# Cross-attention and gate kernel: last group's even steps split by VectorE from PSUM, with a new order of the first products and of the loads

## The chip, the cores and the metric

The kernel runs on one core of a Trainium2 chip. The metric is the device time in microseconds (us) of one execution, as the median of three runs. TensorE multiplies matrices, ScalarE (ACT) computes exponentials and casts, VectorE (DVE) and GpSimd (POOL) do elementwise work, SyncE (SP) issues loads and stores. GpSimd works on SBUF only; the others also on PSUM.

## The reference

```python
x = x + attention(layernorm(x), ctx_768)      # 8 heads of 64, x 1024 x 128, ctx 6404 x 96
x = x + ffn(layernorm(x))
# attention: q = x Wq, k = ctx Wk, v = ctx Wv, softmax(q k^T / 8) v, then Wo, + bo
# ffn: c = sig(x wf' + c0 uf' + bf) c0 + sig(x wi' + c0 ui' + bi) tanh(x wc' + c0 uc' + bc)
#      h = tanh(x wo' + c uo' + bo)      (one step: one token)
```

## The kernel before

All inputs are fp32, and nearly every product is made from bf16 pairs: a value is kept as a high part (its bf16 rounding) and a low part (what is left), and a product is high x high + low x high + high x low. So each value costs a cast and a subtraction.

**Front.** The context (51 tiles of 128 keys) is loaded, turned on TensorE (`context_turned`, C0 to C6), split, and multiplied into V (`v_products`, 26 pairs of tiles, V0 to V25), into the keys of head 0 (K0 to K3) and, with the normalised and turned x (X0, X1), into queries (Q0, Q1). The maxima of the first group (M0 to M25) are taken here too. All these results pass through a ring of four PSUM bank pairs in the order of the list RING. For each, ScalarE writes the high part. The low part is VectorE's, but for 20 of the V pairs: ScalarE copies these to the SBUF tensor `prob` as fp32 and GpSimd subtracts (`v_low`); the list BY_DVE names the V pairs of VectorE. Each engine's order is written out by hand. GpSimd also does half of the layer norm of x, and the two parts of Wo.

**Groups.** There are 16 groups (8 heads x 2 halves of 512 queries), each of 26 steps (two key tiles each, the last one), in 13 blocks of two steps. In a block, TensorE makes the maxima of the next group (two pairs into bank pair `mx`, reduced by VectorE), the scores of two steps (bank pairs sc[0], sc[1]) and the products with V of the block before. The shift by the row's maximum is added by a product (line 777), or, for odd steps from the third on, ScalarE writes it into the banks ahead of the scores (a seeded step, line 1157), which saves TensorE that product. ScalarE writes the exponential to `prob` (line 1139), whose upper half-words are the high part; GpSimd subtracts to get `prob_lo` (line 504). Small work of the group before (division, heads turned, output product with Wo, queries and keys of the next head) is fixed to blocks of the group.

**Last group.** It has no next group, so no maxima. In five even steps (list COPIED: blocks 0, 2, 4, 8, 10) ScalarE makes the exponential twice, into `prob` and into the free `mx`, and VectorE does the low part from `mx` (line 1494); the odd steps after these aren't seeded. GpSimd does the other 21. The layer norm and the turning of half 0's result for the gates lie in the blocks RESIDUAL_AT to LOW_AT on VectorE. After the last block come the first gates, the last products with V and the work of half 1.

In both kernels a step's scores wait until their banks are free:

```python
if step >= 2:
    pe.wait_ge(p_ready, step - 1)
unshifted(step)
shifted(step)
```

Of the kernel before, what the change touches and what calls it, by code (L numbers as in the profile page):

```python
# [60 lines left out]
ROWS_AT, RESIDUAL_AT = Y_AT + 1, Y_AT + 2  # L61
ROOT_AT, NORM_AT, TURNED_AT, KEPT_AT, LOW_AT = range(RESIDUAL_AT + 3, BLOCKS)
# [33 lines left out]
def is_seeded(step):  # L96

    g, s = step // STEPS, step % STEPS
    return s > 1 and s % 2 == 1 and (g < GROUPS_OF_QUERIES - 1 or s // 2 - 1 not in COPIED)

# [6 lines left out]
def is_copied(step):  # L107

    g, s = step // STEPS, step % STEPS
    return g == GROUPS_OF_QUERIES - 1 and s % 2 == 0 and s // 2 in COPIED  # L110


def copied_to(step):

    return len([n for n in range(step + 1) if is_copied(n)])
# [16 lines left out]
def full(what, n):  # L132

    return RING.index(f"{what}{n}") + 1
# [7 lines left out]
def by_pool(i):  # L142

    return len([n for n in range(i) if n not in BY_DVE])

# [25 lines left out]
def build(nc, x, ctx_768, Wq, Wk, Wv, Wo, xbo, wf, uf, bf, wi, ui, bi, wc, uc, bc, wo, uo, fbo, in_c, out):  # L171
    stack = ExitStack()
    with stack:
# [90 lines left out]
        heads_bank = [bank, scb[1]]  # L264
# [45 lines left out]
        lo_dve = sem("lo_dve")  # L310
        pv_done = sem("pv_done")
# [52 lines left out]
        def _(sp):  # L364
            keys = ctx_768[0, 0:WHOLE * P].rearrange("(p t) c -> p t c", p=P)
            for n in range(2):
# [43 lines left out]
        def _(pool):  # L410
# [66 lines left out]
            for i in range(1, 5):  # L477
                v_low(i)
# [6 lines left out]
            for i in range(5, 8):  # L485
                v_low(i)
# [1126 lines left out]
```

## Time and profile before

| | |
|---|---|
| median of 3 runs | 908.01 us (907.53 to 908.22) |
| profiled execution | 908.24 us, its span 905.6 us |
| TensorE busy | 878.1 us (97%) |
| GpSimd busy | 820.5 us (91%) |
| ScalarE busy | 707.2 us (78%) |
| VectorE busy | 605.0 us (67%) |

The span goes from the first to the last instruction in the trace; the rest of the execution's time lies around it. Matmuls are pipelined, and their ends are modelled, so TensorE's busy time is not time at its peak. PE is TensorE's matmuls, PEld its loads of weights.

### The profile page before, as it was taken

Reading aid. Unit: us, or ns where it says so; the run is one execution under the profiler, and the core shown is the slowest. Engines: PE = TensorE matmul, PEld = TensorE weight load, DVE = VectorE, ACT = ScalarE, POOL = GpSimd, SP = SyncE. Lnnn points to the kernel's source line nnn. Section 1 sums busy time; section 2 is a strip of 40 time slices with the busy share of each in tenths; the row PEclk is TensorE's granted clock in tenths of the full one; section 3 lists DMA queues with packets and bytes.
Section 4 is the critical chain, followed back from the end, with each engine's and each line's share of the span. In section 5 each row is a group of like instructions: output and inputs, shape, how many; then the busy total and the mean of one; then the engine's idle time right before and its main releaser. Section 6 shows DMA issues by size and latency. Waiting matters only on the chain.

```text
span 905.6 us, 31540 instructions
## 1 busy us (share of the span) xinstructions
PE 878.1 (97%) x14435; PEld 536.9 (59%) x14468; DVE 605.0 (67%) x648; ACT 707.2 (78%) x803; POOL 820.5 (91%) x465
## 2 busy tenths in 40 slices
PE   6998999999999999999999999999999999999997
PEld 4334566666666665666566666666566666666655
DVE  5886767676766667676766667676666767676434
ACT  6988878787887878787787878787787778787874
POOL 6899998999899988999899988999999998999794
PEclk9999999999999999999999999999999999999999
DMA  8000000000000000000000000000000000000000
GB/s 216 0 1 3 2 2 3 2 2 2 3 2 2 3 3 2 2 3 2 3 2 2 2 3 3 3 2 3 2 2 3 3 2 3 25 3 3 2 2 24
DMA packets 8364, 7.93 MB, mean 9 GB/s; under 512 B 1512, under 2 KB 7272, under 8 KB 8232
## 3 DMA queue, kind: packets, MB, share of 16 engines
q1 hardware_dynamic: 7784, 4.94, 2.2%
q8 instruction: 113, 1.85, 0.8%
q10 hardware_dynamic: 448, 0.98, 0.4%
q14 instruction: 19, 0.16, 0.1%
HBM read 5.39 MB, written 0.52 MB: 7 GB/s over the span
## 4 chain that ended last, share of the span: by engine, by line
PE 71%; POOL 17%; DVE 6%; ACT 4%; issue 2%; DMA 1%; ACTq 0%; POOLq 0%
PE sc L749 21%; POOL prob_lo L504 15%; PE accs L794 10%; PE mx L595 9%; PE accs L796 8%; PE accs L799 8%; PE sc L777 4%; DVE part_max L1342 4%; PE accs L579 2%; ACT prob L1139 2%; PE accs L581 1%; PE accs L583 1%; POOL V L457 1%; DVE o_norm L1444 1%; DMA V<-in_ctx_dram 1%
## 5 line engine op out<-in xcount | busy, mean ns | idle before, releaser
L504 POOL TENSOR_TENSOR prob_lo<-prob 128x1024 bf16<-128x1024 f32 (+1 forms) x411 | 753.7, 1863 | 59.9 <-ACT prob L1139 57.5
L1342 DVE TENSOR_REDUCE part_max<-mx 128x1 f32<-128x1024 f32 x368 | 450.1, 1223 | 221.5 <-PE mx L595 221.1
L1139 ACT ACTIVATE prob<-sc 128x1024 f32<-128x1024 f32 (+1 forms) x416 | 396.8, 1006 | 132.4 <-PE sc L777 132.4
L794 PE MATMUL accs<-V,prob 128*128 128x65 bf16 x3264 | 306.1, 193 | 7.2 <-POOL prob_lo L504 5.1
L796 PE MATMUL accs<-V,prob 128*128 128x64 bf16 x3264 | 304.1, 194 | 0.0
L794 PEld LDWEIGHTS accs<-V,prob 128*128 128x128 bf16 x3264 | 228.2, 98 | 62.5 <-issue 34.5
L749 PE MATMUL sc<-q_hi,K 64*128 64x512 bf16 (+1 forms) x1664 | 244.4, 372 | 0.9 <-DVE part_max L1342 0.9
L796 PEld LDWEIGHTS accs<-V,prob 128*128 128x128 bf16 x3264 | 232.2, 97 | 0.2
L799 PE MATMUL accs<-V,prob_lo 128*128 128x65 bf16 x3264 | 231.2, 193 | 0.0
L1157 ACT CAST sc<-shift 128x1024 f32<-128x1024 bf16 (+1 forms) x187 | 183.3, 980 | 5.9
L749 PE MATMUL sc<-q_lo,K 64*128 64x512 bf16 (+1 forms) x832 | 156.2, 372 | 0.0
L799 PEld LDWEIGHTS accs<-V,prob_lo 128*128 128x128 bf16 x3264 | 154.3, 97 | 0.0
L595 PE MATMUL mx<-K,q_hi 64*128 64x512 bf16 (+1 forms) x860 | 150.4, 358 | 2.8 <-DVE part_max L1342 1.3
L749 PEld LDWEIGHTS sc<-q_hi,K 64*128 64x128 bf16 x1664 | 79.6, 94 | 72.1 <-DVE part_max L1342 1.0
L595 PEld LDWEIGHTS mx<-K,q_hi 64*128 64x128 bf16 x860 | 40.1, 93 | 99.1 <-DVE part_max L1342 63.3
L777 PE MATMUL sc<-shift,ones 64*128 64x512 bf16 x458 | 86.8, 376 | 0.7 <-ACT shift L1149 0.7
L749 PEld LDWEIGHTS sc<-q_lo,K 64*128 64x128 bf16 x832 | 40.6, 94 | 47.5
L457 POOL TENSOR_TENSOR V<-prob,V 128x1024 bf16<-128x1024 f32 x20 | 41.0, 2082 | 1.0 <-ACT prob L1073 1.0
L777 PEld LDWEIGHTS sc<-shift,ones 64*128 64x128 bf16 x458 | 22.3, 94 | 29.1 <-ACT shift L1149 4.1
L1057 ACT CAST K<-accs 128x512 bf16<-128x512 f32 (+1 forms) x49 | 27.1, 554 | 14.1 <-PE accs L583 14.1
L1343 DVE TENSOR_REDUCE part_max<-mx 128x2 f32<-128x528 f32 x31 | 22.0, 709 | 19.0 <-PE mx L595 19.0
L1297 DVE TENSOR_TENSOR K<-accs,K 128x512 bf16<-128x512 f32 (+1 forms) x49 | 31.5, 643 | 0.0
(245 smaller groups left out, 509.9 us busy)
## 6 DMA issues: line engine op xcount, KB each, us to landing
V<-in_ctx_dram SPq DMA_DIRECT2D x3, 384.0 KB, 7.5
V<-in_ctx_dram ACTq DMA_DIRECT2D x2, 384.0 KB, 6.1
V<-in_x_dram SPq DMA_DIRECT2D x2, 256.0 KB, 7.8
K<-in_L_xattn_Wo_dram SPq DMA_DIRECT2D x2, 256.0 KB, 8.8
ctx_lo<-in_x_dram SPq DMA_DIRECT2D x1, 512.0 KB, 4.3
V<-in_ctx_dram SPq DMA_DIRECT2D x3, 96.0 KB, 2.7
V<-in_L_xattn_Wq_dram SPq DMA_DIRECT2D x1, 256.0 KB, 7.1
out_dram<-xnT_lo SPq DMA_DIRECT2D x1, 256.0 KB, 2.3
```

The lines of the kernel that those rows point to most:

```text
L457: pool.tensor_tensor(V4[:, t:t + 2, :, DH + 1:VW], prob[:, s:s + 2, :].rearrange("p a (h c) -> p a h c", h=HEADS), V4[:, t:t + 2, :, 0:DH] ...
L504: pool.tensor_tensor(prob_lo[:, s, :], prob[:, s, :], prob_hi[:, s, :], ALU.subtract).then_inc(lo_pool, 1)
L595: m = pe.matmul(b[:, a, i * n:(i + 1) * n], q_hi[rows, h % 2, q:q + P], K[rows, h % 2, 0, k:k + n], start=i == 0, stop=True, skip_group_ch ...
L749: m = pe.matmul(sc[step % 2][:, a, 0:n], K[half_rows(a), par, part, s * P:(s + 1) * P], q[half_rows(a), par, at:at + n], start=start, stop ...
L777: m = pe.matmul(sc[step % 2][:, a, :], ones[half_rows(a), :], shift[half_rows(a), g % 2, :], start=False, stop=step % 2 == 0, skip_group_c ...
L794: pe.matmul(acc4[:, qt, :], hi, V[:, off:off + DH + 1], start=t == 0 and qt == 0, stop=False, skip_group_check=True)
L796: pe.matmul(acc4[:, qt, 0:DH], hi, V[:, off + DH + 1:off + VW], start=False, stop=False, skip_group_check=True)
L799: m = pe.matmul(acc4[:, qt, :], prob_lo[:, at, qt * P:(qt + 1) * P], V[:, off:off + DH + 1], start=False, stop=True, skip_group_check=True)
L1139: act.activation(p, sc[step % 2][:, :, 0:score_columns(step)], ACT.Exp, scale=SCALE).then_inc(p_ready, 1)
L1157: act.copy(sc[step % 2][:, :, 0:n], rows).then_inc(seeded, 1)
L1297: dve.tensor_tensor(K[:, h % 2, 1, a:b], bank[:, 0:b - a], K[:, h % 2, 0, a:b], ALU.subtract).then_inc(bank_free, 1)
L1342: return dve.tensor_reduce(part_max[:, qts[0], piece:piece + 1], b[:, :, :], AX.XY, ALU.max)
```

## The change

It has three parts.

1. **Last group.** All 13 even steps are split by VectorE. Their scores go into sc[0] and `mx` in turn, ScalarE makes the exponential in place in these banks, once, and VectorE writes both parts: a copy to the high part, then a subtraction. All odd steps from the third on are seeded. GpSimd keeps the odd steps. An even step's scores wait for VectorE's subtraction two even steps earlier. VectorE's squares and the sum of squares of the layer norm of half 0 go to the two blocks after that of the residual (SQUARE_AT). Behind the last block the gates 0 and 2 take other banks, and gate 2 goes ahead of both last products with V.
2. **Front.** A new RING, a new BY_DVE, and new orders on the four engines. GpSimd does the two parts of Wo and two more V pairs between centring and inverse root of the second half. TensorE multiplies an identity with 512 columns as a filler 4 times before the first context, and once ahead of each of the next two.
3. **Loads.** The context loads that ScalarE issued are issued by SyncE, the first two as one transfer each in place of two halves. Queries are numbered so that a partition's four rows of x (and of the output) stand side by side in DRAM, 2 KB in place of four times 512 B.

```diff
-COPIED = [0, 2, 4, 8, 10]
-BY_DVE = [11, 13, 18, 20, 24, len(V_TILES) - 1]
-RING = ("C0 C1 C2 V0 K0 C3 C4 X0 C5 V1 C6 K1 Q0 V2 V25 V3 M0 V4 M1 M2 V5 M3 M4 V6 M5 V7 M6 M7 V8 M8 M9 V9 M10 V10 M11 "
-        "M12 V11 V12 M13 K2 V13 X1 V24 V14 M14 V15 M15 V16 M16 M17 V17 M18 Q1 K3 V18 M19 V19 M20 V20 V21 M21 V22 "
+BY_DVE = [2, 3, 4, 16, 17, len(V_TILES) - 1]
+RING = ("C0 C1 C2 V0 K0 C3 C4 V1 X0 V2 K1 Q0 C5 V3 C6 V4 V5 M0 V6 M1 M2 V7 M3 V8 M4 V9 M5 M6 V10 M7 M8 V11 M9 X1 K2 "
+        "V12 M10 V13 M11 M12 V14 M13 V25 V24 M14 Q1 V15 M15 V16 V17 V18 M16 V19 M17 M18 V20 M19 K3 V21 M20 M21 V22 "
         "M22 V23 M23 M24 M25").split()
...
+def is_split(step):
+
+    return step // STEPS == GROUPS_OF_QUERIES - 1 and step % 2 == 0
...
+        def banks_of(step):
+
+            return mx if is_split(step) and step % STEPS % 4 == 2 else sc[step % 2]
...
             for n in range(2):
-                sp.dma_start(ctx_raw[0:DH, n * FIRST:(n + 1) * FIRST, :],
-                             keys[0:DH, n * FIRST:(n + 1) * FIRST, :]).then_inc(load_first[n], 16)
+                sp.dma_start(ctx_raw[:, n * FIRST:(n + 1) * FIRST, :],
+                             keys[:, n * FIRST:(n + 1) * FIRST, :]).then_inc(load_first[n], 16)
             sp.dma_start(Wv_raw, Wv).then_inc(load_wv, 16)
+            sp.dma_start(ctx_raw[:, CT:2 * CT, :], keys[:, CT:2 * CT, :]).then_inc(load_ctx[1], 16)
             sp.dma_start(Wk_raw, Wk).then_inc(load_wk, 16)
-            sp.dma_start(x_raw[:, 0:QT, :], x[0].rearrange("(n p) d -> p n d", p=P)[:, 0:QT, :]).then_inc(load_x[0], 16)
+            sp.dma_start(ctx_raw[:, 2 * CT:3 * CT, :], keys[:, 2 * CT:3 * CT, :]).then_inc(load_ctx[2], 16)
+            sp.dma_start(x_raw[:, 0:QT, :], rows_in[:, 0, :, :]).then_inc(load_x[0], 16)
...
             v_low(0)
+            v_low(1)
             centre(1, ln_step2)
-            square(1, ln_step2)
-            inverse_root(QT, 2 * QT, ln_step2, 0)
-            normalise(1, ln_step2)
-            for i in range(1, 5):
-                v_low(i)
...
             pool.tensor_copy(Wo_hi[:, :], Wo_raw).then_inc(wo_hi, 1)
-            for i in range(5, 8):
-                v_low(i)
             pool.wait_ge(wo_hi, 1)
             pool.tensor_tensor(Wo_lo[:, :], Wo_raw, Wo_hi[:, :], ALU.subtract).then_inc(wo_lo, 1)
...
+            square(1, ln_step2)
+            v_low(5)
+            v_low(6)
+            inverse_root(QT, 2 * QT, ln_step2, 0)
...
+            keep_busy(free_bank, 4)
             context_turned(0)
+            keep_busy(free_bank, 1)
             context_turned(1)
+            keep_busy(free_bank, 1)
             context_turned(2)
...
-                if step >= 2:
+                if is_split(step) and step % STEPS >= 4:
+                    pe.wait_ge(lo_dve, split_to(step) - 2)
+                elif is_split(step) and step % STEPS == 2:
+                    pe.wait_ge(mx_taken, PAIRS * (GROUPS_OF_QUERIES - 1))
+                elif step >= 2:
                     pe.wait_ge(p_ready, step - 1)
...
+            pe.wait_ge(lo_dve, BLOCKS - 1)
             pe.wait_ge(xn2_kept, 2)
-            gate(0, 0, mxb[0])
+            gate(0, 0, bank)
             gate(0, 1, mxb[1])
+            gate(0, 2, mxb[0])
             p_times_v(N_STEPS - 2)
-            pe.wait_ge(p_ready, N_STEPS - 1)
-            gate(0, 2, scb[0])
             p_times_v(N_STEPS - 1)
...
-                if is_copied(step):
-                    if copied_to(step) == 1:
-                        act.wait_ge(mx_taken, PAIRS * (GROUPS_OF_QUERIES - 1))
-                    else:
-                        act.wait_ge(lo_dve, copied_to(step) - 1)
-                    act.activation(mx[:, :, :], sc[step % 2][:, :, :], ACT.Exp, scale=SCALE)
+                if is_split(step):
+                    b = banks_of(step)[:, :, :]
+                    act.activation(b, b, ACT.Exp, scale=SCALE).then_inc(p_ready, 1)
+                    return
...
-                if is_copied(2 * block_n):
-                    copied_low(2 * block_n)
+                if is_split(2 * block_n):
+                    split(2 * block_n)
+                if final and b == SQUARE_AT:
+                    layer_norm_square(xc, sq2[0], 0, QT, x1_step, 1)
+                if final and b == SQUARE_AT + 1:
+                    layer_norm_var(sq2[0], 0, QT, x1_step, 1)
...
+            def split(step):
                 s = slots(step)
                 dve.wait_ge(p_ready, step + 1)
-                dve.tensor_tensor(prob_lo[:, s, :], mx[:, :, :], prob_hi[:, s, :], ALU.subtract).then_inc(lo_dve, 1)
+                dve.tensor_copy(prob_hi[:, s, :], banks_of(step)[:, :, :]).then_inc(hi_dve, 1)
+                dve.wait_ge(hi_dve, split_to(step))
+                dve.tensor_tensor(prob_lo[:, s, :], banks_of(step)[:, :, :], prob_hi[:, s, :],
+                                  ALU.subtract).then_inc(lo_dve, 1)
```

## Rows read from the trace of the kernel before

**Rows 1.** The page: span, and busy us of each engine.
```profile
span 905.6 us, 31540 instructions
PE 878.1 (97%) x14435; PEld 536.9 (59%) x14468; DVE 605.0 (67%) x648; ACT 707.2 (78%) x803; POOL 820.5 (91%) x465
```

**Rows 2.** Windows: stretch, length, busy of PE, PEld, DVE, ACT, POOL, clock, DMA.
```profile
5.80:73.20 67.40, 60.66 (x332) 26.39 (x334) 54.47 (x57) 57.50 (x65) 58.31 (x38) 1.00 0.25 60
73.20:837.60 764.40, 755.74 (x13157) 470.52 (x13183) 521.80 (x540) 601.80 (x677) 712.22 (x389) 1.00 0.01 3
837.60:888.90 51.30, 48.23 (x867) 31.04 (x867) 19.00 (x20) 41.14 (x47) 43.68 (x25) 1.00 0.01 2
888.90:905.60 16.70, 12.07 (x83) 7.94 (x81) 9.16 (x30) 5.51 (x14) 4.28 (x5) 1.00 0.11 31
```

**Rows 3.** The chain of waits from 800 us on: start, us, what.
```profile
806.88 29.67 POOL prob_lo L504 x16
...
837.73 0.75 PE sc L749 x6
...
841.77 5.61 POOL prob_lo L504 x3
...
856.36 10.21 POOL prob_lo L504 x5
...
888.81 0.66 PE sc L965 x6
```

**Rows 4.** The same chain: a block with maxima, and one of the last group.
```profile
83.19 0.32 PE mx L595 x2
...
86.97 0.32 PE mx L595 x2
...
848.58 0.75 PE sc L749 x6
...
852.04 0.38 PE accs L833
```

**Rows 5.** GpSimd's timeline in the front; in brackets the idle time before.
```profile
10.94 1.04 POOL L440 TENSOR_TENSOR V<-V,stat 128x512 f32<-128x512 f32 x1 [0.89 <-DVE stat L1250]
...
20.33 1.04 POOL L440 TENSOR_TENSOR V<-V,stat 128x512 f32<-128x512 f32 x1 [0.86 <-DVE stat L1250]
...
26.36 1.01 POOL L415 TENSOR_TENSOR stat<-stat 128x4 f32<-128x4 f32 x1 [3.88 <-DVE stat L1265]
...
66.99 6.11 POOL L457 TENSOR_TENSOR V<-prob,V 128x1024 bf16<-128x1024 f32 x3 [0.99 <-ACT prob L1073]
74.31 11.15 POOL L504 TENSOR_TENSOR prob_lo<-prob 128x1024 bf16<-128x1024 f32 x6 [1.20 <-ACT prob L1139]
```

**Rows 6.** TensorE's timeline (two context turns), and the DMA view (x).
```profile
8.12 1.94 PE L552 MATMUL sc<-ident,V 128*96 128x128 f32 x8 [1.56 <-DMA V<-in_ctx_dram]
...
14.40 1.08 PE L552 MATMUL sc<-ident,V 128*96 128x128 f32 x8
...
V<-in_x_dram SPq DMA_DIRECT2D x1, 256.0 KB, 6.9
```

**Rows 7.** Groups of instructions, GpSimd, 5.8 to 73.2: busy us, mean ns.
```profile
L457 POOL TENSOR_TENSOR V<-prob,V 128x1024 bf16<-128x1024 f32 x20 | 41.0, 2082 | 1.0 <-ACT prob L1073 1.0
```

**Rows 8.** Groups of instructions, VectorE, in the last group.
```profile
L1494 DVE TENSOR_TENSOR prob_lo<-mx,prob 128x1024 bf16<-128x1024 f32 x5 | 6.1, 1225 | 21.3 <-ACT prob L1139 21.3
L1255 DVE TENSOR_TENSOR ctx_lo<-ctx_lo,stat 128x512 f32<-128x512 f32 x1 | 2.3, 2340 | 0.0
...
L1500 DVE TENSOR_TENSOR ctx_lo<-accs,ctx_lo 128x512 f32<-128x512 f32 x1 | 0.7, 681 | 0.0
```

**Rows 9.** Groups of instructions, ScalarE and GpSimd, in the last group.
```profile
L1157 ACT CAST sc<-shift 128x1024 f32<-128x1024 bf16 x6 | 6.1, 1017 | 0.2
L1135 ACT ACTIVATE mx<-sc 128x1024 f32<-128x1024 f32 x5 | 5.0, 1009 | 3.7 <-PE sc L777 3.7
...
L504 POOL TENSOR_TENSOR prob_lo<-prob 128x1024 bf16<-128x1024 f32 x21 | 40.6, 1955 | 7.6 <-ACT prob L1139 7.6
```

More of the change, by code:

```diff
@@ L96, in is_seeded, with split_to @@
 def is_seeded(step):
-    g, s = step // STEPS, step % STEPS
-    return s > 1 and s % 2 == 1 and (g < GROUPS_OF_QUERIES - 1 or s // 2 - 1 not in COPIED)
+    s = step % STEPS
+    return s > 1 and s % 2 == 1
 def seeds_to(step):
     return len([n for n in range(step + 1) if is_seeded(n)])
[L107 to L115, printed above, removed]
+def is_split(step):
+    return step // STEPS == GROUPS_OF_QUERIES - 1 and step % 2 == 0
+def split_to(step):
+    return len([n for n in range(step + 1) if is_split(n)])
 def queries_of(r):
@@ L142, in by_pool @@
 def by_pool(i):
-    return len([n for n in range(i) if n not in BY_DVE])
+    order = [int(u[1:]) for u in RING if u[0] == "V" and int(u[1:]) not in BY_DVE]
+    return order.index(i) if i in order else len(order)
 def bank_order():
@@ L493, in _ @@
                 pool.tensor_tensor(gsum[:, w, :], gate_raw[:, 3 + w, :], cbc, ALU.mult).then_inc(gate_sum, 1)
-            for i in range(10, len(V_TILES)):
-                if i == 13:
-                    pool.wait_ge(ring_full, full("X", 1))
-                    pool.memset(V4[:, 30:WHOLE, :, DH], 1.0).then_inc(ones_ready, 1)
-                if i not in BY_DVE:
-                    v_low(i)
+            v_low(7)
+            normalise(1, ln_step2)
+            pool.wait_ge(ring_full, full("C", GROUPS - 1))
+            pool.memset(V4[:, 0:10, :, DH], 1.0).then_inc(ones_ready, 1)
+            v_low(8)
+            v_low(9)
+            pool.wait_ge(ring_full, full("X", 1))
+            pool.wait_ge(pool_w, 3)
+            pool.wait_ge(ln_step2, LN_STEPS)
+            pool.memset(V4[:, 30:WHOLE, :, DH], 1.0).then_inc(ones_ready, 1)
+            v_low(10)
+            v_low(11)
+            v_low(12)
+            v_low(13)
+            v_low(14)
+            v_low(24)
+            v_low(15)
+            v_low(18)
+            v_low(19)
+            v_low(20)
+            v_low(21)
+            v_low(22)
+            v_low(23)
             def low_part(step):
@@ L508, in _ @@
                     inverse_root(0, QT, x1_step, 1)
-                if not is_copied(2 * block_n):
+                if not is_split(2 * block_n):
                     low_part(2 * block_n)
@@ L667, in v_products, with keep_busy @@
                 m.then_inc(ring_full, 1)
+            def keep_busy(b, n):
+                for _ in range(n):
+                    pe.matmul(b, identb[:, :], identb[:, :].rearrange("p (a k) -> p a k", a=1).broadcast_to([P, 4, P]), start=True, stop=True, skip_group_check=True)
+            free_bank = accs[:, 0, :].rearrange("p (a k) -> p a k", a=4)
+            keep_busy(free_bank, 4)
             context_turned(0)
+            keep_busy(free_bank, 1)
             context_turned(1)
+            keep_busy(free_bank, 1)
             context_turned(2)
@@ L748, in product @@
                     at = half * QG + (a * n if n < QG else 0)
-                    m = pe.matmul(sc[step % 2][:, a, 0:n], K[half_rows(a), par, part, s * P:(s + 1) * P],
+                    m = pe.matmul(banks_of(step)[:, a, 0:n], K[half_rows(a), par, part, s * P:(s + 1) * P],
                                   q[half_rows(a), par, at:at + n], start=start, stop=stop, skip_group_check=True)
@@ L776, in shifted @@
                 for a in range(2):
-                    m = pe.matmul(sc[step % 2][:, a, :], ones[half_rows(a), :], shift[half_rows(a), g % 2, :],
+                    m = pe.matmul(banks_of(step)[:, a, :], ones[half_rows(a), :], shift[half_rows(a), g % 2, :],
                                   start=False, stop=step % 2 == 0, skip_group_check=True)
@@ L1105, in _ @@
             v_high(11)
+            x_high(1)
+            first_keys_high(2)
             v_high(12)
-            first_keys_high(2)
             v_high(13)
-            x_high(1)
+            v_high(14)
+            v_high(25)
             v_high(24)
-            v_high(14)
+            first_queries_high(1)
             v_high(15)
@@ L1227, in _ @@
             act.activation(table[:, :], gate_bias[:, 0:1], ACT.Sigmoid)
-            gate(0, 0, mxb[0])
-            gate(0, 1, mxb[1][:, :])
-            gate(0, 2, scb[0])
+            gate(0, 0, bank)
+            gate(0, 1, mxb[1])
+            gate(0, 2, mxb[0])
             last_heads_kept(0)
```

134 lines of the change are left out of this document (58 added, 76 removed).

## Prediction

> **What bounds the kernel now.** I first read the page's busy shares [rows 1] and then four stretches of the windows view [rows 2]. TensorE is busy 97% of the span, but that is a modelled busy. The stretches differ: in the front (to 73.2 us) no engine is full, in the long middle TensorE is, and in the last group (837.6 to 888.9) TensorE, ScalarE and GpSimd are at 94%, 80% and 85% while VectorE is busy only 19.0 of 51.3 us. So the middle, which the change leaves alone, is taken as it is; only the two ends can move.
>
> The middle sets its own pace. One block of it took 3.78 us (from 83.19 to 86.97) [rows 4], two GpSimd subtractions take 3.71 (29.67 us for 16) [rows 3], and the extra TensorE work of a group lifts TensorE above that. What starts the middle earlier should end it earlier by the same amount.
>
> Third, the chain of waits in the last group [rows 3]: it runs through GpSimd's prob_lo (16 in a row up to 836.55, then 3 from 841.77, 5 from 856.36). GpSimd subtracts 21 of the 26 steps there, one of them half size, and slows to 1.96 us each [rows 9]. TensorE's own work in a block without maxima is smaller: from 848.58 to 852.04 is 3.46 us, of which 0.22 is a shift product that a seeded step does without, so 3.24 [rows 4]. GpSimd's handover, not TensorE's work, ends last in this group.
>
> Fourth, GpSimd's timeline in the front [rows 5]. It works nearly without a pause from 10.94 on; its pauses are 0.86 (before 20.33), 3.88 (before 26.36, where it waits for VectorE's variance of the second half) and 0.99 us (before 66.99). Its 20 V subtractions take 2.08 us each [rows 7]. The first exponential starts at 73.2, GpSimd's first prob_lo at 74.31. The other engines have 54 to 61 busy us in a 67.4 us front [rows 2], so GpSimd is nearest to full, and the others stand close behind it.
>
> **The front, step by step.** Amount of work: the same 20 V subtractions on GpSimd, 6 on VectorE, the same products and maxima. Only order and loads change.
>
> The long pause: Wo_hi and Wo_lo (some 1.2 and 2.1 us, both independent of the layer norm), and V pairs 5 and 6 now stand ahead of the second inverse root. That fills the 3.88. V pair 1 directly behind V pair 0 fills the 0.86. V pair 5 must have been copied by ScalarE by then; its queue from V0 on has about 13 operations of 0.9 us, which brings the copy to some 25.7, about 0.5 late. Net on GpSimd: 3.9 + 0.9 - 0.5 = 4.3 us.
>
> The start: GpSimd's centring at 10.94 waits for x, which landed 6.9 us after its issue at 3.04 [rows 6]. x is now issued about 1 us later, behind two context loads, but has 2 KB runs per partition in place of 512 B, and the context loads no longer run in a second queue beside it. Bounds: 1 us later (the delay of the issue alone) to 1.9 us earlier (if it lands as soon as the bytes ahead of it are through). I take 0.8 earlier, because ahead of x stand the same bytes as before.
>
> TensorE's 6 filler products of 512 columns: 4 run while it waits for the first context; 2 stand between the context turns and cost at most 0.4 each. Eight turns took 1.94 us at 8.12 and 1.08 at 14.40 [rows 6], while the granted clock in the windows view stands at 1.00, of 2.4 GHz, for every stretch [rows 2]. By the durations there are some 0.9 us to win on each of the turns of groups 1 and 2, if fillers bring on the shorter turns earlier. By the Trainium skill (TensorE: Matmul & The Clock Gate, Part 1) activity is what releases the half-rate clock, so the fillers would work; by the granted clock of the rows there is nothing to release. I count nothing for it by itself: what it gives is in the 0.8 above, since GpSimd waits for x and not for TensorE. ScalarE no longer issues four loads (until 3.3 us); its first cast waited for a load anyway, so 0.
>
> Sum on GpSimd: 4.3 + 0.8 = 5.1. But the other three engines cannot all follow: TensorE has 60.7 busy us and shares four bank pairs with the other three. I take 4.5 for the front, with bounds 2 (only half of the pauses filled, x no earlier) and 7 (all pauses filled, 1.9 us from x).
>
> **The last group, step by step.** Removed: 5 extra exponentials into mx (1.01 us each [rows 9]), and from GpSimd 8 more even steps, which leaves it 13 odd ones, about 24 us of work in some 48. Added: 5 more seeds on ScalarE of 1.02 [rows 9], so that its sum stays (26 + 12 operations of about 1 us in 13 blocks, 2.9 per block), and 5 shift products fewer on TensorE (1.1 us). VectorE gets 13 pairs of copy and subtraction.
>
> Prices that no row has. The copy of 128x1024 from PSUM: the nearest row is the subtraction from mx, 1.225 us for the same elements [rows 8]; bounds 0.68 (what 512 elements with a PSUM operand cost) and 2.34 (what a 512-element operation with both operands in SBUF costs beside a busy GpSimd [rows 8]). I take 1.22: it reads no SBUF. The exponential in place: 1.01 from bank to bank [rows 9]; bounds 1.01 and 2.0 (if read and write of one bank followed each other); I take 1.01. The pair is then 1.22 + 0.04 + 1.23 = 2.49 us.
>
> TensorE's own sum: 13 blocks of 3.24 = 42.1; closing pair of products 1.6; half-size steps -1.2; heads, output product, output rows, normalised rows turned 0.3 + 0.4 + 0.5 + 0.5; three gates of 0.65, 1.95; wait for the division 0.6, as VectorE does it behind the first pair. Total 46.8 us.
>
> VectorE's lateness: products of an even step are due 3.9 us after its scores; exponential and pair need 1.0 + 2.5 and a few hops, so the slack is 0.3 to 0.4 us, and VectorE has 0.75 us free per block. Its other work must fit in there. Residual, mean and centring (block 5) are 0.68 + 1.0 + 0.7 to 2.34. The centring falls into a pause of GpSimd by my count, so 0.7, and the products of block 5 are late by 0.8. Square (block 6) and variance (7) stand behind their pairs and fit but for 0.2; the final normalising (block 9) meets a GpSimd subtraction and makes 0.3; the low part of the normalised rows (block 12) is in front of the last pair, 0.5, partly under the gates. Sum 1.8 us of stalls, bounds 0 and 5 (three operations at 2.34 and copies a little longer).
>
> Last group: 46.8 + 1.8 = 48.6, against 888.81 - 837.66 = 51.2 before [rows 3], so 2.6 us less. Bounds: 4.4 less (no stall) and 0.6 more (all stalls).
>
> **The tail** (888.9 to 905.6) keeps its chain: heads, output, rows, layer norm, gates. The gates of half 0 end a little earlier and were not on that chain: 0.
>
> **Sum.** 4.5 + 2.6 = 7.1 us less than the profiled execution's 908.24 (its span is 905.6, the 2.6 around it stay): 901.1. The median of the runs is 0.2 lower, so I predict 901.0.
>
> **Rivals.**
> 1. The front hardly moves, as the bound passes from GpSimd to the bank ring: PE, ScalarE and VectorE each have over 54 us of work, and a V pair that comes early delays a max pair. Then 0.5 to 1.5 from the front and 2.6 from the last group: 904 to 905. Against it: the 3.88 us pause is plain, and independent work is put in it. Chance 0.15.
> 2. The last group hardly moves: VectorE's 13 pairs of 2.49 (32.4 us) and its 10 us of other work make 42 of 47 us, and every lateness hits products within 0.4 us. With bounds near their upper ends the group keeps its 51 us: 903 to 904. Chance 0.17.
> 3. The other side: the copy takes the SBUF ports that VectorE shares with GpSimd, and costs up to 2.34 in place of 1.22. The pair is then 3.6 us and VectorE, at 13 x 3.6 + 10 = 57 us, bounds the group: 6 us more than before, less 4.5 from the front, so 909 to 910. It decides as soon as the pair is over about 3.3 us. For it: operations with two SBUF operands pay this [rows 8]. Against it: those with a PSUM operand do not (0.68). The Trainium skill (SBUF — State Buffer, Who interferes with whom) names copies and casts as operations that can take the shared pair; the page VectorE: DVE Perf Modes (Why PSUM operands drop a tier) lets a PSUM source use one port alone, and by that the rival falls. An in-place exponential of 2 us ends the same way. Chance 0.06.
> 4. The change does nothing by its sum: a new wait at the start of the front (x later by 1 us, V5 late by more) and a full last group, 907 to 909. Chance 0.05.
>
> The forecast's own case has 0.57 (898 to 903.5). To be told from no change a difference must be over 0.2%, 1.8 us. Faster by that: 0.57, most of rivals 1 and 2 (0.3), together 0.87; within: 0.06; slower: 0.07. The range reaches from 897.5 (both parts near their upper bounds) to 905.3 (rival 1 with it).
>
> **What the next profile would show.** GpSimd without a pause over 1.5 us between 11 and 66; the first exponential at 68 to 69.5; ScalarE's exponentials in place at 1.0; copies at 1.22; prob_lo on GpSimd at about 1.87 in the last group, with half of its time idle; TensorE's waits there for VectorE, at blocks 5 to 10, of under 1 us each; the last group in 48 to 49.5 us. I am wrong if the copy is over 1.5 us, if the pairs start late because ScalarE is (it has 0.3 us of slack per block), or if VectorE's maxima in the front, and not GpSimd, hold the first scores.

## The result: 904.67 us, where 901.0 was predicted

| | before | after |
|---|---|---|
| median | 907.88 us (907.20 to 908.22, 6 runs) | 904.67 us (903.00 to 905.58, 6 runs) |
| profiled execution, span | 908.24, 905.6 | 903.56, 900.5 |
| first exponential | 73.21 | 71.09 |
| from there to the last group's first exponential | 765.63 | 765.70 |
| last group, from its first exponential to the division behind its products | 50.01 | 47.00 |
| rest | 16.75 | 16.71 |

The ratio is 0.9961 (0.9951 to 0.9971): faster by 0.4%, about half of what was forecast. The four lower rows are stretches of the profiled executions. The last group gave 3.0 us where 2.6 was forecast; the front gave 2.1 where 4.5 was.

The page of the changed kernel, and its windows (columns as in [rows 2], which they answer to):

```profile
span 900.5 us, 31543 instructions
PE 876.5 (97%) x14431; PEld 535.1 (59%) x14464; DVE 628.4 (70%) x669; ACT 707.3 (79%) x803; POOL 805.0 (89%) x457
```

```profile
5.40:71.10 65.70, 58.80 (x331) 24.81 (x333) 57.08 (x57) 57.37 (x66) 58.25 (x38) 1.00 0.23 61
71.10:835.60 764.50, 755.78 (x13157) 470.33 (x13183) 521.77 (x540) 601.81 (x677) 712.68 (x389) 1.00 0.01 3
835.60:883.80 48.20, 46.40 (x855) 29.80 (x856) 39.83 (x41) 41.60 (x47) 28.10 (x17) 1.00 0.01 2
883.80:900.50 16.70, 12.03 (x83) 7.93 (x81) 9.20 (x30) 5.25 (x13) 4.02 (x5) 1.00 0.09 32
```

Middle and tail stand as before. In the last group VectorE went from 19.0 to 39.8 busy us, GpSimd from 43.7 to 28.1, and TensorE, with 46.4 of 48.2, is the fullest.

**The front.** GpSimd's timeline (columns as in [rows 5]):

```profile
10.26 1.04 POOL L448 TENSOR_TENSOR V<-V,stat 128x512 f32<-128x512 f32 x1 [0.58 <-DVE stat L1270]
...
25.12 1.04 POOL L453 TENSOR_TENSOR V<-V 128x512 f32<-128x512 f32 x1
29.53 4.09 POOL L465 TENSOR_TENSOR V<-prob,V 128x1024 bf16<-128x1024 f32 x2 [3.37 <-ACT prob L1095]
...
58.45 12.24 POOL L465 TENSOR_TENSOR V<-prob,V 128x1024 bf16<-128x1024 f32 x6 [0.57 <-ACT prob L1095]
72.19 1.89 POOL L521 TENSOR_TENSOR prob_lo<-prob 128x1024 bf16<-128x1024 f32 x1 [1.50 <-ACT prob L1159]
```

The old pause of 3.88 us ahead of the inverse root is gone, but one of 3.37 stands in its place, ahead of V pair 5, where 0.5 was allowed. VectorE's timeline and then TensorE's show what was late:

```profile
18.29 0.67 DVE L1268 TENSOR_REDUCE stat<-V 128x4 f32<-128x512 f32 x1
18.99 1.85 DVE L1270 TENSOR_SCALAR stat<-stat 128x4 f32<-128x4 f32 x1
20.76 0.68 DVE L1323 TENSOR_TENSOR xnT_lo<-sc,xnT_hi 128x512 bf16<-128x512 f32 x1
```

```profile
21.80 0.38 PE L578 MATMUL accs<-xnT_hi,WqD_lo 128*128 128x512 bf16 x1 [1.55 <-DVE xnT_lo L1323]
...
26.02 0.38 PE L678 MATMUL sc<-Wv_hi,ctx_hi 96*128 96x512 bf16 x1
```

and ScalarE's copy of V pair 5:

```profile
28.44 1.01 ACT L1095 COPY prob<-sc 128x1024 f32<-128x1024 f32 x1
```

The products for V pair 5 begin at 26.02 and end at 27.48, and TensorE has no pause between 21.80 and there: first queries, C5, V3, C6 and V4 stand ahead of them. ScalarE writes the high part at 27.52 and makes the copy at 28.44; GpSimd starts at 29.53. In front of the queries TensorE waited 1.55 us for x's low part, which stood behind a scaling of four numbers per partition that took 1.85 us.

**The last group.** Groups of instructions from 835.6 to 883.8 (busy us, mean ns; they answer to [rows 8] and [rows 9]):

```profile
L521 POOL TENSOR_TENSOR prob_lo<-prob 128x1024 bf16<-128x1024 f32 (+1 forms) x15 | 26.7, 1786 | 18.4 <-ACT prob L1159 18.4
L824 PE MATMUL accs<-V,prob 128*128 128x65 bf16 x216 | 20.0, 195 | 1.6 <-DVE prob_lo L1514 1.3 <-DVE o_norm L1457 0.4
...
L824 PEld LDWEIGHTS accs<-V,prob 128*128 128x128 bf16 x216 | 15.0, 98 | 7.3 <-DVE prob_lo L1514 4.2 <-issue 1.7 <-DVE o_norm L1457 0.9
...
L1512 DVE CAST prob<-sc 128x1024 bf16<-128x1024 f32 x7 | 9.3, 1331 | 5.3 <-ACT sc L1154 5.3
L1514 DVE TENSOR_TENSOR prob_lo<-sc,prob 128x1024 bf16<-128x1024 f32 x7 | 8.6, 1225 | 0.2
...
L1154 ACT ACTIVATE sc<-sc 128x1024 f32<-128x1024 f32 x7 | 7.1, 1008 | 2.4 <-PE sc L807 2.3
...
L1294 DVE TENSOR_TENSOR ctx_lo<-ctx_lo,stat 128x512 f32<-128x512 f32 x1 | 1.1, 1099 | 0.0
```

The exponential in place costs what one from bank to bank does (1008 ns), the subtraction 1225, the copy 1331. GpSimd idles 18.4 us. TensorE's matmuls stand idle 1.3 us for VectorE (its weight loads, which run beside them, 4.2). The chain of waits of the group shows where VectorE's other work makes an even step late (compare [rows 3], where GpSimd stood):

```profile
850.73 1.02 ACT sc L1154
851.77 1.35 DVE prob L1512
...
854.28 0.69 DVE ctx_lo L1521
855.00 0.70 DVE stat L1268
855.72 0.18 DVE stat L1270
855.92 0.69 DVE ctx_lo L1275
856.62 1.23 DVE prob L1512
857.87 1.24 DVE prob_lo L1514
859.15 0.21 PE accs L824
```

### The profile page after: what moved, and what is told of

It is laid out like the page before. It is cut to its first block, busy times and chain, and to the rows that moved or that the text cites. A ratio compares the mean times of both kernels' runs of the same rounds, so it can differ in the third digit from the quotient of the medians.

```text
span 900.5 us, 31543 instructions
## 1 busy us (share of the span) xinstructions
PE 876.5 (97%) x14431; PEld 535.1 (59%) x14464; DVE 628.4 (70%) x669; ACT 707.3 (79%) x803; POOL 805.0 (89%) x457
## 3 DMA queue, kind: packets, MB, share of 16 engines
q8 instruction: 113, 1.85, 0.9%
## 4 chain that ended last, share of the span: by engine, by line
PE 72%; POOL 12%; DVE 10%; ACT 3%; issue 1%; DMA 1%; SPq 0%; POOLq 0%
PE sc L775 21%; POOL prob_lo L521 12%; PE accs L824 10%; PE mx L612 9%; PE accs L826 9%; PE accs L829 8%; DVE part_max L1355 5%; PE sc L807 4%; PE accs L596 2%; PE accs L598 1%; PE accs L600 1%; ACT prob L1159 1%; DVE prob L1512 1%; ACT V L1088 1%; DVE o_norm L1457 1%
## 5 line engine op out<-in xcount | busy, mean ns | idle before, releaser
L521 POOL TENSOR_TENSOR prob_lo<-prob 128x1024 bf16<-128x1024 f32 (+1 forms) x403 | 738.3, 1861 | 70.7 <-ACT prob L1159 68.3
L1159 ACT ACTIVATE prob<-sc 128x1024 f32<-128x1024 f32 (+1 forms) x403 | 384.8, 1005 | 127.2 <-PE sc L807 127.2
L775 PE MATMUL sc<-q_hi,K 64*128 64x512 bf16 (+1 forms) x1640 | 240.8, 372 | 1.2 <-DVE part_max L1355 1.1
L1177 ACT CAST sc<-shift 128x1024 f32<-128x1024 bf16 x192 | 188.4, 981 | 6.1
L775 PE MATMUL sc<-q_lo,K 64*128 64x512 bf16 (+1 forms) x820 | 153.9, 372 | 0.0
L612 PEld LDWEIGHTS mx<-K,q_hi 64*128 64x128 bf16 x856 | 39.8, 93 | 98.8 <-DVE part_max L1355 63.8
L807 PE MATMUL sc<-shift,ones 64*128 64x512 bf16 x436 | 82.6, 376 | 0.7 <-ACT shift L1169 0.7
L775 PEld LDWEIGHTS sc<-q_lo,K 64*128 64x128 bf16 x820 | 40.0, 94 | 46.8
```

The costliest lines, as they stand in the source:

```text
L521: pool.tensor_tensor(prob_lo[:, s, :], prob[:, s, :], prob_hi[:, s, :], ALU.subtract).then_inc(lo_pool, 1)
L612: m = pe.matmul(b[:, a, i * n:(i + 1) * n], q_hi[rows, h % 2, q:q + P], K[rows, h % 2, 0, k:k + n], start=i == 0, stop=True, skip_group_ch ...
L775: m = pe.matmul(banks_of(step)[:, a, 0:n], K[half_rows(a), par, part, s * P:(s + 1) * P], q[half_rows(a), par, at:at + n], start=start, st ...
L807: m = pe.matmul(banks_of(step)[:, a, :], ones[half_rows(a), :], shift[half_rows(a), g % 2, :], start=False, stop=step % 2 == 0, skip_group ...
L1159: act.activation(p, sc[step % 2][:, :, 0:score_columns(step)], ACT.Exp, scale=SCALE).then_inc(p_ready, 1)
L1177: act.copy(sc[step % 2][:, :, 0:n], rows).then_inc(seeded, 1)
```

## The experiments

My theory after the result: the last group went as worked out; the front lost its gain ahead of V pair 5, and GpSimd's chain still carries that delay to the first exponential. Rivals: the loads or fillers gave or took it; VectorE's maxima or ScalarE hold the second half of the front, so that GpSimd's pause is worth nothing; the last group gained by GpSimd's relief alone, not by the shift products saved.

### The parts by themselves

First the change's parts: the last group alone (GpSimd, VectorE and the banks as in the diff, front as before); front and loads alone; loads alone; everything but the fillers.

```diff
# last group alone: the kernel before with the hunks of the last group; RING, BY_DVE and the loads stay
-COPIED = [0, 2, 4, 8, 10]
+SQUARE_AT = RESIDUAL_AT + 1
...
# everything but the fillers: the changed kernel without
-keep_busy(free_bank, 4)
 context_turned(0)
-keep_busy(free_bank, 1)
 context_turned(1)
-keep_busy(free_bank, 1)
```

> The kernel before with the changes of the last group alone. Theory A (the two parts add up, and what the median lost beside the profile does not come from the last group): the last group, from its first exponential to the reciprocal behind its last products, takes 47.0 us in place of 50.0, and the time falls by 3.0 us (0.33%). Theory B (the shorter group pays for part of its gain with a lower granted clock in some executions): the profile shows 47.0, but the median falls by only 1.5 to 2 us, and the runs' clocks are under 1.0. Theory C (the gain depends on the front): under 1 us.

> The kernel before with the new front (order, loads, fillers) alone. Theory A: first exponential at 71.1 in place of 73.2, the middle unchanged, time 2.1 us less (0.23%). Theory B: the lower clock of some executions comes with the front; then this kernel's median falls by only 0.5 to 1 us and its clocks are under 1.0, and the last group alone keeps its 3.0.

> The kernel before with the loads alone (all issued by SyncE, x in 2 KB runs). Theory A: x lands 0.7 us earlier (9.3), GpSimd's first centring at 10.3, but the pause before the second inverse root takes it up, so the first exponential moves by 0 to 0.3 us and the time stays. Theory B: what comes earlier at the start is carried to the end: 0.7 us less.

> The changed kernel without the six filler products at its start. Theory A: the turns of context groups 1 and 2 take about 1.9 us again in place of 1.08, but VectorE waits for x until 9.3 anyway, so the first exponential stays at 71.1 (to 0.2) and the time that of the changed kernel. Theory B: the fillers carry the front's gain, and the first exponential comes 0.9 to 1.8 us later. Theory C: the fillers cause the lower clock of some executions; without them the median falls to within 0.5 us of the fastest run.

| | median (range), us | ratio (interval) | first exponential | to the last group | last group |
|---|---|---|---|---|---|
| last group alone | 904.34 (903.97 to 905.65) | 0.9963 (0.9950 to 0.9975) | 72.64 | 765.66 | 46.99 |
| front and loads | 907.40 (906.10 to 909.66) | 0.9994 (0.9986 to 1.0003) | 71.39 | 766.82 | 50.01 |
| loads alone | 907.98 (907.07 to 909.06) | 0.9998 (0.9989 to 1.0007) | 72.90 | 766.78 | 50.01 |
| without fillers | 904.75 (903.31 to 904.89) | 0.9961 (0.9948 to 0.9973) | 72.33 | 766.87 | 46.97 |

The last group alone has the whole gain that the medians show (before had 908.04 us beside these four). The loads have none that can be measured: their centring comes 0.30 us earlier in this profile and the first exponential 0.31. The front is 1.8 us earlier in its profile, yet its median is only 0.64 us under before's, and the interval of its ratio takes in no change; this is theory B of its expectation. Part of the gain went in a place that neither the prediction nor its rivals had: the stretch behind the first exponential is 1.2 us longer in three of these profiles. The windows of 1 us of the kernel with front and loads alone:

```profile
72.00:73.00 1.00, 0.00 (x0) 0.00 (x0) 1.00 (x1) 1.00 (x2) 0.51 (x1) 1.00 0.00 0
73.00:74.00 1.00, 0.89 (x8) 0.45 (x10) 0.51 (x2) 0.97 (x2) 1.00 (x1) 0.83 0.00 0
74.00:75.00 1.00, 1.00 (x8) 0.27 (x6) 0.76 (x1) 0.42 (x2) 1.00 (x2) 0.50 0.00 0
75.00:76.00 1.00, 1.00 (x8) 0.31 (x4) 0.00 (x0) 0.98 (x1) 1.00 (x1) 0.50 0.00 0
76.00:77.00 1.00, 1.00 (x13) 0.44 (x10) 0.33 (x1) 0.76 (x1) 1.00 (x2) 0.50 0.00 0
77.00:78.00 1.00, 1.00 (x36) 1.00 (x34) 0.89 (x1) 0.97 (x2) 1.00 (x1) 0.96 0.00 0
```

The third value from the end is the granted clock. TensorE is idle while ScalarE makes the first shift and the first exponentials, and then works at 0.50, that is 1.2 of 2.4 GHz, for some 3 us. In the profiled executions of before and after the clock stands at 1.00 in the same windows, although TensorE idles there as long (2.0 of 3 us from 70 to 73 in after):

```profile
72.00:73.00 1.00, 0.20 (x2) 0.12 (x4) 0.75 (x1) 1.00 (x2) 0.81 (x1) 1.00 0.00 0
```

TensorE's timeline has the same two pauses, 0.68 us ahead of the first exponential and 1.32 or 1.33 behind its start, in all seven profiles of kernels without the fillers tested next; three of the seven show the fall. The runs' mean clocks suggest that the fall comes in some executions of a kernel and not in others. Of the six runs of the changed kernel the two with a mean granted clock of 1.000 took 903.00 and 903.56 us, the four with 0.994 to 0.998 took 904.47 to 905.58; of front and loads alone, five runs at 0.999 or 1.000 took 906.10 to 906.59, and six at 0.996 or 0.997 took 907.40 to 909.66. Clock is not all of a run's scatter: the last group alone has 1.000 in all five runs and took 903.97 to 905.65.

The runs also say where the fall is more frequent. A mean clock of 0.997 or less stands in 3 of 67 runs with the old loads (before, the last group alone, and the old way in 12 steps further down), in 11 of 33 with the new loads and none of the next fillers, and in 2 of 37 with both. At 0.998 or less it is 6, 17 and 18, but 0.998 says little: without fillers the profile with this value shows the fall, while that of x's low part first shows it only behind TensorE's last product, from 897 us on, where it costs nothing. All three profiles with the fall have the new loads. Why the loads should matter no run shows, and the new front with the old loads was not run.

By the Trainium skill (TensorE: Matmul & The Clock Gate, Part 1) the lower clock is the state that the engine falls back to without activity; the trace agrees so far, with idle stretches ahead of the fall, though the same stretches stand in before and after without one. So work for the idle TensorE was the next test.

### Fillers behind the first scores, x's low part first, the norm on GpSimd, one more V pair on VectorE

The first adds 3 and 6 fillers (`fill` is `keep_busy` under a new name), and the other three each add one edit to it:

```diff
 minus_max_rows(0)
+fill(free_bank, 3)            # TensorE; and fill(free_bank, 6) in block 0
 shifted(0)
...
 # x's low part first (VectorE)
+x_low(0)
 dve.wait_ge(load_x[1], 16)
 layer_norm_mean(x_raw, QT, 2 * QT, ln_step2, 0)
-x_low(0)
...
 # norm on GpSimd: centring, square and last scaling of half 0, from VectorE
+pool.tensor_tensor(xc[:, 0:QT, :], x1[:, 0:QT, :], stat_of(0), ALU.subtract)
...
 # one more V pair on VectorE, behind first_max(16)
-BY_DVE = [2, 3, 4, 16, 17, len(V_TILES) - 1]
+BY_DVE = [2, 3, 4, 16, 17, 19, len(V_TILES) - 1]
```

> The changed kernel with fillers (512 columns) on TensorE where it waits around the first exponentials: 3 behind the product of the maxima's rows, 6 behind the second max pair of block 0. Theory A (the front's gain is lost again in many executions because TensorE falls to 1.2 GHz right behind the first exponentials): the windows from 72 to 78 show 1.00 in the profile, the runs' clocks are 0.999 to 1.000, and the median is at the fastest of the changed kernel, 903.0 to 903.6. Theory B (the lower clocks have another place): the clocks stay at 0.994 to 0.998 and the median at 904.7.

> The same with fillers, and on VectorE the low part of the first turned x ahead of the mean of the second half. Theory A (the front's gain is short of its forecast because the mean's scaling waits 1.7 us for GpSimd and stands ahead of the low part that the first queries need): the queries' product at 20.1 in place of 21.8, GpSimd's pause before V pair 5 from 3.4 to about 1.8 us, the first exponential 1.0 to 1.6 us earlier (69.5 to 70.1). Theory B (the front is held by ScalarE's sum of work in its second half): the queries come earlier, but the first exponential moves by less than 0.4 us.

> The changed kernel with those fillers, and in the last group the centring, the square and the last factor of the layer norm of half 0 on GpSimd in place of VectorE. Theory A (VectorE's lateness in blocks 5 to 9 is what is left between TensorE's work and the group's 47.0 us): TensorE's waits for VectorE's low parts fall from 5.5 to under 3 us and the group takes 45.0 to 45.8 us. Theory B (the wait only changes its owner, as GpSimd's subtractions of the odd steps come 1 us late): the group stays at 47.0 to 0.3.

> The changed kernel with those fillers, and V pair 19 given to VectorE: ScalarE loses a copy (0.92 us), GpSimd a subtraction (2.04), VectorE gains one (1.14), in the second half of the front. Theory A (ScalarE bounds that half): first exponential 0.5 to 0.9 us earlier. Theory B (VectorE's maxima bound it): 0.3 to 1.1 us later. Theory C (GpSimd bounds it, as the prediction had it): up to 2 us earlier.

| | median (range), us | ratio (interval) | first exponential | last group |
|---|---|---|---|---|
| fillers behind the first scores | 902.92 (902.71 to 904.92) | 0.9952 (0.9939 to 0.9964) | 71.69 | 47.01 |
| and x's low part first | 902.49 (901.81 to 903.26) | 0.9941 (0.9929 to 0.9953) | 70.62 | 46.99 |
| and norm on GpSimd | 902.83 (902.56 to 904.25) | 0.9948 (0.9934 to 0.9961) | 71.81 | 46.82 |
| and one more V pair on VectorE | 906.16 (904.87 to 907.65) | 0.9979 (0.9970 to 0.9987) | 73.80 | 47.01 |

With the fillers TensorE is busy in the idle stretch (first row; front and loads alone has 0.00 there), and the clock holds in the profile:

```profile
72.00:73.00 1.00, 1.00 (x7) 0.51 (x6) 0.87 (x1) 1.00 (x2) 0.20 (x1) 1.00 0.00 0
...
74.00:75.00 1.00, 0.94 (x12) 0.25 (x8) 1.00 (x1) 0.97 (x2) 1.00 (x2) 1.00 0.00 0
75.00:76.00 1.00, 1.00 (x18) 0.46 (x15) 0.26 (x2) 1.00 (x2) 1.00 (x1) 1.00 0.00 0
```

The stretch to the last group is 765.64 us. So it is, to 0.1 us, in all seven profiles with these fillers, where three of the seven without lost 1.2 us; but the changed kernel's own profile held the clock without them. The median is 1.75 us under the changed kernel's, though measured at another time; by the ratios to before, 0.9952 and 0.9961, it is 0.8 us, and their intervals overlap. So that the fillers keep the clock is likely, and what they are worth in the median is not shown. Two of the five runs still show 0.997 and 0.998.

With x's low part ahead of the mean, VectorE, TensorE and GpSimd read, one after another:

```profile
19.55 0.69 DVE L1326 TENSOR_TENSOR xnT_lo<-sc,xnT_hi 128x512 bf16<-128x512 f32 x1 [0.69 <-ACT xnT_hi L1063]
```
```profile
20.89 0.38 PE L578 MATMUL accs<-xnT_hi,WqD_lo 128*128 128x512 bf16 x1 [0.16 <-issue]
```
```profile
29.05 4.10 POOL L465 TENSOR_TENSOR V<-prob,V 128x1024 bf16<-128x1024 f32 x2 [2.41 <-ACT prob L1098]
```

TensorE's wait of 1.55 us is gone, and GpSimd's pause is 0.96 us shorter, where the expectation had 1.6. The pause of 2.41 us that is left was not taken apart. To see what such a change is worth, I split the time to the first exponential of every profile at two starts on GpSimd: its first centring, which waits for x, and its V pair 5.

| profile of | centring | from there to V5 | V5 to first exponential |
|---|---|---|---|
| after | 10.26 | 19.27 | 41.56 |
| front and loads alone | 10.55 | 19.27 | 41.57 |
| without early fillers | 10.72 | 20.04 | 41.57 |
| fillers behind first scores | 10.81 | 19.32 | 41.56 |
| norm on GpSimd | 10.97 | 19.28 | 41.56 |
| x's low part first | 10.75 | 18.30 | 41.57 |
| one more V pair on VectorE | 10.86 | 19.54 | 43.40 |

Except for the last row, which has another split, the last column is constant: what reaches V pair 5 late reaches the first exponential late by the same amount. In the changed kernel GpSimd pauses only once between V pair 5 and the last V pair, for 0.57 us, so its chain carries the delay of 2.9 us over what I allowed to the end. The rows show this for the 0.77 and the 0.97 us by which they differ; for the rest of the 2.9 us it is an inference.

The profile without early fillers is 0.77 us longer up to V pair 5. Its first four V products begin 0.43 us apart in place of 0.22, and GpSimd waits 0.75 us for V pair 1:

```profile
10.98 0.63 PE L678 MATMUL accs<-Wv_hi,ctx_hi 96*128 96x512 bf16 x1
11.40 0.63 PE L679 MATMUL accs<-Wv_lo,ctx_hi 96*128 96x512 bf16 x1
```

That the fillers prevent this is not shown. Such slow products stand in two of the five profiles without early fillers (the other is the old way in 12 steps, where they cost its front nothing), and in part in one of the nine with them (one more V pair on VectorE); before, the last group alone and the loads alone have 0.21 to 0.25 us. And the medians, 904.75 and 904.67 us, show no gain.

With the old order centring to first exponential is 62.27 us (before), 62.28 (last group alone) and 62.26 (loads alone); with the new one 60.83. So the new order is worth 1.4 us, and x_low's place 1.0 more.

One more V pair on VectorE takes 2.07 us from GpSimd, and the first exponential comes 1.8 us later by the last column, later than any of the three theories had it. GpSimd now waits for ScalarE's copies, and these wait behind TensorE and VectorE's maxima:

```profile
59.32 2.07 POOL L465 TENSOR_TENSOR V<-prob,V 128x1024 bf16<-128x1024 f32 x1 [0.57 <-ACT prob L1097]
63.14 2.06 POOL L465 TENSOR_TENSOR V<-prob,V 128x1024 bf16<-128x1024 f32 x1 [1.74 <-ACT prob L1097]
67.26 6.13 POOL L465 TENSOR_TENSOR V<-prob,V 128x1024 bf16<-128x1024 f32 x3 [2.06 <-ACT prob L1097]
```

So for this pair, in this place, GpSimd's relief costs more than it gives. The norm on GpSimd shortens the group by 0.2 us, as its theory B had it: TensorE waits less for VectorE, and 0.6 us (matmuls) for GpSimd instead.

### What pays in the last group

Two kernels take the mechanism apart. One is the kernel before with its old way (second exponential into `mx`) in 12 even steps in place of 5; it relieves GpSimd alike, but no odd step may be seeded then. The other keeps the new way but never uses `mx`.

```diff
-COPIED = [0, 2, 4, 8, 10]                                   # the old way, 12 steps
+COPIED = list(range(BLOCKS - 1))
...
-            return mx if is_split(step) and step % STEPS % 4 == 2 else sc[step % 2]
+            return sc[step % 2]                              # one bank pair
...
-                    pe.wait_ge(lo_dve, split_to(step) - 2)
+                    pe.wait_ge(lo_dve, split_to(step) - 1)
```

> The kernel before, its front and order, with 12 of the 13 even steps of the last group (5 of 13 before) done in its old way: a second exponential into the spare bank pair for VectorE to subtract from. It moves the same work off GpSimd as the change does, but leaves out the copy by VectorE and, with it, gives up the seeds, so that 7 more shift products of 0.22 us run on TensorE than before. Theory A (TensorE's own work sets the last group once GpSimd is relieved): 47.0 us of the changed kernel plus 12 shift products of 0.22 us, less some 0.8 us of waits for VectorE that fall away as its piece is 1.23 us and not 2.56: 48.8 us (48.3 to 49.3), kernel at 906.6 to 907.2. Theory B (it was GpSimd's relief alone that paid): 47.0 us or less, kernel at 904.5 to 905.2. Theory C (the old way had its best split already): 50 us, no change.

> The changed kernel with fillers behind the first scores (902.9 us), but the even steps of the last group all stay in their own bank pair of the scores, and the next even step's product waits until VectorE has read it. Theory A (the second bank pair carries the gain): product with shift about 1.1 us, exponential 1.0, copy 1.33, subtraction 1.23 and 0.2 of hops run one behind another for each block, 4.9 us in place of 3.5: the group takes 62 to 66 us and the kernel 918 to 922. Theory B (in place is enough, since products of V and of the odd step fill the gap): the group stays at 47 to 49 us.

The old way in 12 steps took 908.58 us (908.04 to 909.32; ratio 1.0003, 0.9994 to 1.0012), its last group 50.60: that nothing is won was the third theory, and the group is even 0.6 longer. GpSimd has 29.6 us of work in 51.9, near the 28.1 of the changed kernel, and TensorE has 49.2 where before has 48.2:

```profile
838.10:890.00 51.90, 49.23 (x881) 31.39 (x881) 24.79 (x27) 40.69 (x47) 29.61 (x18) 1.00 0.01 2
```
```profile
L504 POOL TENSOR_TENSOR prob_lo<-prob 128x1024 bf16<-128x1024 f32 (+1 forms) x16 | 28.5, 1788 | 22.3 <-ACT prob L1139 22.3
...
L777 PE MATMUL sc<-shift,ones 64*128 64x512 bf16 x52 | 9.9, 376 | 0.0
```

All 26 steps have a shift product (52 matmuls, two of a step side by side), where before has 19 and after 14. At 0.22 us each, before to here is +1.5 us of work and, as the group grew by 0.6, 0.9 us fewer waits; before to after is -1.1 us of work and, as it shrank by 3.0, 1.9 fewer waits. TensorE's idle time in the windows says the same with smaller steps: 3.1 us before, 2.7 here, 1.8 after. To the changed kernel this one lacks 3.6 us, of which the 12 shift products are 2.6. So relieving GpSimd won nothing where shift products were paid for it. What the saved shift products would bring without GpSimd's relief no run shows. (I counted on 48.8 us and got 50.60: VectorE's part, which starts only behind two exponentials, is still waited for, 1.8 us by the matmuls.)

With one bank pair the group took 62.18 us (one run, 918.71 us), as the first theory had it. VectorE's timeline has a period of 4.77 us per block, against TensorE's 3.5:

```profile
852.40 1.33 DVE L1513 CAST prob<-sc 128x1024 bf16<-128x1024 f32 x1 [1.26 <-ACT sc L1155]
853.76 1.22 DVE L1515 TENSOR_TENSOR prob_lo<-sc,prob 128x1024 bf16<-128x1024 f32 x1
854.91 0.68 DVE L1452 TENSOR_TENSOR yT<-accs,yT 128x512 f32<-128x512 f32 x1
857.17 1.34 DVE L1513 CAST prob<-sc 128x1024 bf16<-128x1024 f32 x1 [1.58 <-ACT sc L1155]
```

So the second bank pair is needed: without it the group is 12 us longer than before's.

### A faster version

To x's low part first I added three more fillers between the turns of the first two groups of context tiles, and then the norm on GpSimd as well.

```diff
 context_turned(0)
-fill(free_bank, 1)
+fill(free_bank, 4)
 context_turned(1)
```

> The kernel with x_low ahead of the mean and fillers behind the first scores (902.5 us), and three more filler products between the turns of the first and the second group of context tiles, so that TensorE has no pause of 1.7 us there. Theory A (the 1.08 us turns of groups 1 and 2 depend on TensorE having been busy just before): both turns take 1.08 us in the profile, no matter the execution; the median falls towards the best single run, to 902.0 (901.7 to 902.4). Theory B (what decides those turns is not what TensorE did in the microseconds before): turns vary as before and the median stays at 902.5, or rises by up to 0.4 us where a filler stands ahead of a landed load.

> As the kernel with more fillers, and with centring, square and the last scaling of half 0's norm in the last group on GpSimd instead of VectorE. By theory A (the two edits are independent and the norm on GpSimd is worth the 0.2 us that the profile gave it): 0.1 to 0.2 us less than the kernel with more fillers, 901.8 us. By theory B (a wait for VectorE became one for GpSimd, nothing is won): equal within 0.3 us.

More fillers: 902.33 us (901.57 to 902.81; ratio 0.9931, 0.9917 to 0.9944). In its profile both turns take 1.08 us, but they do so in profiles without the three fillers too, and centring to V5 stays 18.30 us, so these fillers have shown no gain. All edits: 901.75 us (901.65 to 901.84; ratio 0.9925, 0.9913 to 0.9938), its last group 46.80 us. The step between the two (0.6 us in the medians, 0.2 in the group) is inside their intervals, but all edits together are 6.5 us faster than the kernel before (908.21 us beside them), and have the lowest median measured.

## Why the prediction was right and wrong

The time fell into the range (897.5 to 905.3) and on the right side, but not into the forecast's own case (898 to 903.5). It came out at the 904 to 905 us of rival 1. The range was wide enough to take in a front that failed; the sum behind 901.0 did not come out, and of the signs that it named, two did not appear: GpSimd had a pause of 3.37 us where none over 1.5 was to be, and the first exponential came at 71.09 us, not at 68 to 69.5. Rival 1 had the front lose its gain to the bank ring, with 0.5 to 1.5 us left of it. The new order's 1.4 us lie in that, and what holds V pair 5 is indeed TensorE's order of the ring; but no free bank was waited for there, as TensorE ran without a pause. The 3.7 us between 901.0 and 904.67 are these.

- **V pair 5, "about 0.5 late": the step that failed.** I took the arrival of V5 from ScalarE's queue alone and got 25.7. TensorE's order holds it: products from 26.02 to 27.48, ScalarE's copy at 28.44, GpSimd's start at 29.53, a pause of 3.37 us. GpSimd's pauses then add up: 3.88 + 0.86 - 3.37 = 1.4 us from the order, as measured, where I had 4.3. The sum on GpSimd was the right one to make (V5 to first exponential is 41.56 us whatever came ahead), and the cap by the other engines never came to bear on what the front did gain.
- **The loads, 0.8 us earlier.** In the two first profiles centring starts 0.68 us earlier. But with the old loads it starts at 10.36, 10.94 and 11.38 us in three profiles, with the new ones at 10.26 to 11.09 in eleven. The effect is less than this scatter, and loads alone had a ratio of 0.9998.
- **The early fillers, counted at nothing** by themselves: no run shows more. The one profile without them is 0.77 us longer, by slow V products that two of five profiles without them have, and in part one of nine with them. The turns are not it: one or both took 1.94 us in two profiles that kept the front's gain in full.
- **The last group, 48.6 us forecast, 48.2 measured** on the same bounds. TensorE's own work is 46.4 (46.8 forecast) and the rest, 1.8, is what I gave for stalls. The exponential in place is 1.01 as taken, the copy 1.33 and not 1.22, the subtraction 1.23, GpSimd's subtraction 1.90 (1.87). The centring fell into a pause of GpSimd, 0.69 us.
- **"GpSimd's handover, not TensorE's work, ends last": half right.** The old way in 12 steps took GpSimd out and won 0.9 us of waits (0.4 by TensorE's idle time), less than its added shift products. The change did both at once, and the gain of each alone is not measured.
- **The middle**: 765.63 and 765.70 us; a block's pace did not change.
- **Not in my cases: the clock behind the first exponentials.** It costs 1.2 us in a profile that has it, in some executions. The median of the changed kernel lies 1.1 us above its profiled execution: its two runs at 1.000 have spans of 900.5 and 901.1 us, the four below of 902.0 to 902.6. The fall would explain that, but no trace of those four was kept, and the time around the span, 1.9 to 3.3 us, and the landing of the loads vary too.
- **Rival 2** (the group keeps its 51 us) and **rival 3** (the copy at up to 2.34 us; it took 1.33) fell.

In sum, from 901.1: 2.4 us from the front, -0.4 from the group, 0.1 from the middle, 0.4 around the span (3.06 us in place of 2.64) give the profiled 903.56; 1.1 more lies between it and the median, most of it likely the clock.

## What to carry to other kernels

When independent work is moved into a pause, follow the next operand back through every engine's hand-written order, not through the queue of the engine that delivers it: the pause may only change its place. When a step is moved to another engine to relieve one, count what it costs the engine that is full; relief without a saving there was worth nothing. And look for idle stretches of TensorE ahead of a long dense stretch: three of seven profiles lost 1.2 us behind such a stretch, and none of seven with a few filler products in it. A single profile, or a median measured at another time, doesn't settle what such an edit is worth.

## What the runs showed of the hardware

- A scaling of 4 numbers per partition on VectorE took 1.85 us at 18.99, beside GpSimd's subtraction that ran until 20.82, and 0.17 us wherever GpSimd was idle. The centring of the norm in the last group took 0.69 to 0.70 us and its last scaling 1.10, with GpSimd idle for part of them, against 2.34 and 2.26 in before, with GpSimd at work throughout. By the Trainium skill (SBUF — State Buffer, Who interferes with whom) a `tensor_scalar` can enter the mode that takes the port pair shared with GpSimd, and then one waits for the other's whole instruction; the trace agrees.
- VectorE's copy from PSUM to SBUF, 128x1024, fp32 to bf16 (into every second half-word), takes 1.33 us, 0.1 more than a subtraction with the same PSUM operand and one more from SBUF, beside a busy and an idle GpSimd alike.
- The granted clock fell to 0.50 in the front too, from 9 to 12 us, in the profile of one more V pair on VectorE; every other profile prints 1.00 there, also those in which eight turns take 1.94 us and not 1.08, or V products begin 0.43 us apart and not 0.22. So at the start of the span the durations tell more than the printed clock.
- The same loads land up to 1.0 us apart from execution to execution (x at 9.37 to 10.38 us with the old loads, at 9.27 to 10.09 with the new), and the first exponential moves with them.
